# Sparse attention's threshold search: three steps and sixteen candidates in place of six and eight

## The chip, the cores and the metric

The kernel runs on 1 core of one Trainium2 chip. The metric is the device time of one execution in microseconds. The kernel before took 1660.41 us (median of 3 runs, 1655.26 to 1664.9). Its engines are TensorE (PE; its weight loads are PEld), VectorE (DVE), ScalarE (ACT), GpSimd (POOL) and SyncE (SP), which issues most transfers. Each has its own instruction stream; they wait for each other by semaphores.

## The reference

Two transformer layers with adaLN modulation are computed one after the other on an input of 4 x 1024 x 128 floats. Layer 0 is causal attention and a top-2 mixture of 8 experts. Layer 1 fuses dense attention (16 heads of 8) with a sparse attention, then has a feed-forward part, and a top-2 mixture of experts with a capacity. The change lies in the sparse attention of layer 1. There each of the 4 x 1024 rows of scores keeps only its largest fifth, 204 of 1024:

```
Q = src @ Qp_w.T + Qp_b
K = src @ Kp_w.T + Kp_b
V = src @ Vp_w.T + Vp_b
QK = einsum('bqr,bkr->bqk', Q, K) / sqrt(64)
aw = softmax(QK, axis=-1)
kk = max(1, int(s * 0.2))                  # s = 1024: 204
topv, topi = top_k(aw, kk)
sparse_attn = zeros_like(aw).at[bi, si, topi].set(topv)
sparse_attn = sparse_attn / (sum(sparse_attn, axis=-1) + 1e-09)
sparse_output = einsum('bqk,bkd->bqd', sparse_attn, V)
fused = sig * dense_output + (1 - sig) * sparse_output
```

## The kernel before

The program runs stage after stage: layer 0's attention (`front`), its experts (`experts0`), the projections of layer 1 (`combine_and_project`), both attentions of layer 1 together (`attend`, L2157), two repairs that run only if a flag is set (`heads_again`, `sparse_again`), and `tail` with the rest. Only `attend` and its constants are touched.

`attend` runs 16 groups: for each of 4 batches (`over_batches`: the first batch written out, the others in a loop of each engine) 4 groups of four heads. In a group, 32 steps `n` of dense attention go through: TensorE makes a block of scores (`score`, L2414), ScalarE takes its exponential (L2388), TensorE multiplies it by the values into `pv_ps` (`values`, L2431). A group also treats two tiles `t` (0 and 1) of 128 rows of the sparse attention, as side work that sits at fixed steps: after step `PE_AT[i]` on TensorE and after step `ACT_AT[i]` on ScalarE. The side work on TensorE goes through one PSUM bank pair, `misc`, in this order within a group:

- step 0 and 4, `sparse_scores` (L2451): scores of tile 0 and 1 of this group
- step 8, `turn_out` (L2458): transposes the previous group's dense output `pv`
- step 11, `turn_weights` (L2465) and step 15, `sparse_values` (L2472): transposes the previous group's weights of tile 0, then multiplies them by the sparse values
- step 19 and 23: the same for tile 1.

Each use waits until the use before it has been read (`misc_used`). ScalarE has `rows_excess` (a sum of the positive scores of a row) of tile 0 and 1 at steps 3 and 8, `rows_exp` (the exponentials `e` of the sparse scores) at 14 and 22, and `keep_turned` (the transposed weights out of `misc`) at 12 and 20.

VectorE works through one sequence a group, written out in `body`, with no steps of its own; it meets the others by semaphores alone:

1. `weigh` of the previous group's tile 0 (below)
2. `keep_scores` of tile 0: copies the sparse scores out of `misc` into `s` (L2525), and releases `misc` (L2527)
3. `keep_pv`: waits for the last `values` of the previous group and copies `pv_ps` to `pv` (L2521)
4. `weigh` of the previous group's tile 1
5. `keep_scores` of tile 1, which releases `misc` for `turn_out`
6. `start_search` of tile 0 (L2571), `heads_out` (L2535 to L2550), `start_search` of tile 1
7. six steps of `search`, with `keep_out` (L2557: the previous group's sparse output of tile 0 or 1 out of `misc`) behind the steps `DVE_AT`, that is the second and the fifth.

The search looks for a threshold `at` for each row, such that a count of scores at or above it is near 204. `start_search` sets it from `rows_excess` under the assumption of a bell-shaped distribution and counts over the row of 1024. A step of `search` moves `at` by the count's distance from `AIM`, times `gain` and a factor of `TRUST`, and counts again (L2586, once for each tile). `weigh` then masks out what is at or above the threshold (L2596), takes the 8 largest of the rest with MAX8 (L2598), picks the one that is the 204th of the row (L2601), and zeroes the exponentials below it (L2607). This is exact if the count lies between `IN_MIN` = 197 and `IN_MAX` = 203 and nothing is tied with the 204th; `doubts` checks this for all rows at the end of the stage, and sets a flag otherwise. With the flag set, `sparse_again` finds the 204 largest of each row by 25 rounds of MAX8 and match_replace, and one more MAX8, for all 32 tiles.

Of the kernel before, what the change touches and what calls it, by code (L numbers as in the profile page):

```python
# [15 lines left out]
P = 128  # L16
# [86 lines left out]
def bc(ap, n):  # L103

    return ap.unsqueeze(1).to_broadcast([ap.shape[0], n, ap.shape[1]])
# [2030 lines left out]
        a.clear_sems()  # L2136


SEARCH = 7

TRUST = (0.85, 0.8, 0.5, 0.5, 0.35, 0.35)
IN_MIN, IN_MAX = TOP - 7, TOP - 1
AIM = 0.5 * (IN_MIN + IN_MAX)

Z_TOP, DENSITY, MEAN_EXCESS = 0.8416, 0.2800, 0.3989423
# [5 lines left out]

PE_AT = (0, 4, 8, 11, 15, 19, 23)
ACT_AT = (3, 8, 14, 22, 12, 20)
DVE_AT = (1, 4)


def attend(nc, g, f, scratch):  # L2157
# [10 lines left out]
    with ExitStack() as ctx:  # L2168
# [23 lines left out]
        gain = a.sb("gain", [P, len(TRUST), 2])  # L2192
        count = a.sb("count", [P, 2])
        off = a.sb("off", [P, 2])
        square = a.sb("off_squared", [P, 2])
        near = a.sb("near", [P, 2, 8])
        order = a.sb("order", [P, 8])
        pick = a.sb("pick", [P, 8])
        rank = a.sb("rank", [P, 2])
        cut = a.sb("cut", [P, 2])  # L2200
        nears = a.sb("nears", [P, TILES, 8])
        nearer = a.sb("nearer", [P, TILES, 8])
        ranks = a.sb("ranks", [P, TILES])
        cuts = a.sb("cuts", [P, TILES])
        wrong = a.sb("wrong", [P, TILES])
# [51 lines left out]
        with nc.Block() as block:  # L2257
# [43 lines left out]
            @block.gpsimd  # L2301
            def _(pool):

                def stage_values(b, group):
                    if group >= 2:

                        pool.wait_ge(pv_done, (b * GROUPS + group - 1) * NT)
                    pool.tensor_copy(  # L2308
                        v_pad[:, group % 2, :, :, 0:DH],
                        f.v[:, bass.ds(b * NT, NT), group * 32 : group * 32 + 32].rearrange("p n (h d) -> p n h d", d=DH),  # L2310
                    ).then_inc(v_staged, 1)

                def stage_keys(b):
                    pool.tensor_copy(keys[:], f.sparse_k[:, bass.ds(b, 1), :].rearrange("p b t -> p (b t)")).then_inc(keys_staged, 1)

                stage_keys(0)
                pool.iota(order[:], pattern=[[1, 8]], base=1, channel_multiplier=0, allow_small_or_imprecise_dtypes=True).then_inc(const_ready, 1)
                for k, part in enumerate(TRUST):
                    pool.memset(trust[:, k, :], part / (T * T * DENSITY * MEAN_EXCESS)).then_inc(const_ready, 1)
                pool.wait_ge(const_ready, 1 + len(TRUST))  # L2320
                stage_values(0, 0)
                pool.wait_ge(v_staged, 1)
                f.pads(pool, 1, pads_ready, 0)
                pool.tensor_tensor(gated[:], g.mods[1][:, :, GA * C : GA * C + C], bc(g.row("L1_attn_ln2_b"), B), ALU.mult).then_inc(gated_ready, 1)
                pool.wait_ge(gated_ready, 1)

                def gate(b, last):
                    rows = g.x[:, bass.ds(b * NT, NT), :]
                    pool.tensor_tensor(rows, rows, gated[:, bass.ds(b, 1), :].to_broadcast([P, NT, C]), ALU.add)
                    if not last:  # L2330
                        pool.wait_ge(misc_made, use(b, LAST, 1))
                        stage_keys(b + 1)
                    pool.wait_ge(pv_done, (b + 1) * GROUPS * NT)

                for group in range(1, GROUPS):
                    stage_values(0, group)
                gate(0, False)
                with pool.Fori(1, B - 1) as b:
                    for group in range(GROUPS):
                        stage_values(b, group)  # L2340
                    gate(b, False)
                for group in range(GROUPS):
                    stage_values(B - 1, group)
                gate(B - 1, True)
# [172 lines left out]
            def _(dve):  # L2517
# [55 lines left out]

                def search(step, k):

                    step(dve.tensor_scalar(off[:], count[:], -AIM, None, ALU.add))
                    step.settle()
                    step(dve.tensor_tensor(square[:], off[:], off[:], ALU.mult))
                    step(dve.tensor_tensor(off[:], off[:], gain[:, k, :], ALU.mult))
                    step.settle()  # L2580
                    step(dve.scalar_tensor_tensor(out=off[:], in0=square[:], scalar=(AIM - IN_MIN + 0.5) ** 2, in1=off[:], op0=ALU.is_gt, op1=ALU.mult))
                    step.settle()
                    step(dve.tensor_tensor(at[:], at[:], off[:], ALU.add))
                    step.settle()
                    for t in range(2):
                        step(dve.tensor_scalar(junk[:], s[:, t, :], at[:, t : t + 1], None, ALU.is_ge, ALU.add, accum_out=count[:, t : t + 1]))  # L2586
                        step.settle()

                def weigh(step, b, group, t):

                    one = slice(t, t + 1)
                    half = group % 2
                    if t == 0:
                        step(dve.tensor_scalar(rank[:], count[:], -1.0, float(TOP), ALU.mult, ALU.add))
                    dve.wait_ge(sparse_exp, (b * GROUPS + group) * 2 + t + 1)
                    step(dve.scalar_tensor_tensor(out=junk[:], in0=s[:, t, :], scalar=at[:, one], in1=e[:, t, :], op0=ALU.is_lt, op1=ALU.mult))  # L2596
                    step.settle()
                    step(dve.max(near[:, t, :], junk[:]))  # L2598
                    step.settle()
                    step(  # L2600
                        dve.scalar_tensor_tensor(  # L2601
                            out=pick[:], in0=order[:], scalar=rank[:, one], in1=near[:, t, :], op0=ALU.is_equal, op1=ALU.mult, accum_out=cut[:, one]
                        )
                    )
                    step.settle()
                    step(
                        dve.scalar_tensor_tensor(  # L2607
                            out=e[:, t, :], in0=e[:, t, :], scalar=cut[:, one], in1=e[:, t, :], op0=ALU.is_ge, op1=ALU.mult, accum_out=w_sum[:, half, one]
                        )
                    )  # L2610
                    if t == 1:

                        tiles = bass.ds(b * NT + 2 * group, 2)
                        step(dve.tensor_copy(nears[:, tiles, :], near[:]))
                        step(dve.tensor_copy(ranks[:, tiles], rank[:]))
                        step(dve.tensor_copy(cuts[:, tiles], cut[:]))
                        step.settle()

                        step(dve.scalar_tensor_tensor(out=w_sum[:, half, :], in0=z[:], scalar=1e-9, in1=w_sum[:, half, :], op0=ALU.mult, op1=ALU.add))
                        step.settle()  # L2620
                        dve.reciprocal(w_sum[:, half, :], w_sum[:, half, :]).then_inc(w_ready, 1)
                        dve.wait_ge(w_ready, b * GROUPS + group + 1)
                    else:
                        step.settle()

                def doubts(step):

                    step(dve.tensor_scalar(wrong[:], ranks[:], float(TOP - IN_MAX), None, ALU.is_lt))
                    step(dve.tensor_scalar(tied[:], ranks[:], 1.0, None, ALU.add))
                    step.settle()  # L2630
                    step(dve.scalar_tensor_tensor(out=wrong[:], in0=ranks[:], scalar=float(TOP - IN_MIN), in1=wrong[:], op0=ALU.is_gt, op1=ALU.max))
                    step(dve.tensor_tensor(nearer[:], bc(order[:], TILES), tied[:].unsqueeze(2).to_broadcast([P, TILES, 8]), ALU.is_equal))
                    step.settle()
                    step(dve.tensor_tensor(nearer[:], nearer[:], nears[:], ALU.mult))
                    step.settle()
                    step(dve.reduce_max(tied[:], nearer[:], AX.X))
                    step.settle()
                    step(dve.tensor_tensor(tied[:], tied[:], cuts[:], ALU.is_equal))
                    step.settle()
                    step(dve.scalar_tensor_tensor(out=tied[:], in0=cuts[:], scalar=0.0, in1=tied[:], op0=ALU.is_gt, op1=ALU.mult))  # L2640
                    step.settle()
                    step(dve.tensor_tensor(wrong[:], wrong[:], tied[:], ALU.max))
                    step.settle()
                    step(dve.reduce_max(f.doubt[:, 1:2], wrong[:], AX.X))
                    step.settle()
# [1104 lines left out]
```

## Time and profile before

| | |
|---|---|
| time of the profiled execution | 1658.42 us |
| its span | 1656.3 us |
| mean granted TensorE clock | 0.879 of full speed |
| median of 3 runs | 1660.41 us |
| stage `attend` in the trace | about 577 to 1299 us |
| PE, DVE, ACT, POOL busy | 1265.6, 1048.5, 950.7, 420.5 us |

The profile is of one execution. "Busy" is time in which an engine executes an instruction; waits, branches and semaphore instructions aren't counted. The granted clock says which share of 2.4 GHz TensorE had. A number in brackets behind an instruction of the timeline is the idle time of its engine before it, and the arrow names what ended it. The engine name with a q (DVEq) stands for that engine's sequencer, here a semaphore instruction. All times are in us from the start of the span.

### The profile page before, as it was taken

The numbers are of one execution on the slowest core, as the hardware profiler recorded it, in microseconds if no ns is written. First come the engines' busy times: TensorE is split into PE (matmuls) and PEld (weight loads), VectorE is DVE, ScalarE is ACT, GpSimd is POOL, SyncE is SP. The second block draws the span as 40 slices with busy tenths as digits, with TensorE's granted clock in tenths as the row PEclk, the third lists the DMA queues.
The fourth block names the chain that finished last, engine by engine and source line by source line (L and its number), as shares of the span: only waits on it lengthen the run. The fifth ranks groups of instructions, "written<-read, shape, count | busy, mean of one in ns | idle before, by whom it ended". The sixth has DMA issues, their size and how long they took to land. (4 is left out here: it accounts for less than half of the span.)

```text
span 1656.3 us, 26717 instructions
## 1 busy us (share of the span) xinstructions
PE 1265.6 (76%) x8120; PEld 791.6 (48%) x8121; DVE 1048.5 (63%) x2933; ACT 950.7 (57%) x1407; POOL 420.5 (25%) x462
## 2 busy tenths in 40 slices
PE   6996459588686689899989898989998596664551
PEld 4875458577683323333333333333333574663551
DVE  5563425446367578888888888888888286430212
ACT  4663313123255388888878788878887185432330
POOL 5255670633329210000000000000000004345333
PEclk9998678898789789999999999999999697776875
DMA  8600122221225622222222222221200221112222
GB/s 263 188 4 23 40 67 59 60 71 56 59 59 195 186 40 33 33 37 36 33 35 37 37 35 36 37 37 31 32 17 4 87 71 42 42 34 73 72 55 67
DMA packets 114780, 100.39 MB, mean 61 GB/s; under 512 B 10882, under 2 KB 99424, under 8 KB 114656
## 3 DMA queue, kind: packets, MB, share of 16 engines
q1 hardware_dynamic: 101256, 78.64, 20.0%
q0 software_dynamic: 8192, 16.79, 3.5%
q10 hardware_dynamic: 5208, 3.43, 0.8%
q8 instruction: 63, 1.03, 0.3%
q14 instruction: 61, 0.50, 0.1%
HBM read 54.51 MB, written 44.30 MB: 60 GB/s over the span
## 5 line engine op out<-in xcount | busy, mean ns | idle before, releaser
L2388 ACT ACTIVATE probs<-scores_ps 128x1024 f32<-128x1024 f32 x512 | 504.7, 1027 | 100.3 <-PE scores_ps L2414 96.7
L2414 PE MATMUL scores_ps<-q_pack,k_pack 64*128 64x512 f32 x1024 | 243.1, 499 | 58.0 <-ACT probs L2388 37.2
L2431 PE MATMUL pv_ps<-probs,v_pad 128*32 128x512 f32 x2048 | 284.4, 629 | 1.1 <-ACT probs L2388 1.1
L2414 PEld LDWEIGHTS scores_ps<-q_pack,k_pack 64*128 64x128 f32 x1024 | 97.8, 188 | 347.5 <-ACT probs L2388 267.7
L2586 DVE TENSOR_SCALAR_CACHE_REDUCE junk<-sparse_scores,at 128x1024 f32<-128x1024 f32 x192 | 245.6, 1279 | 6.9
L1401 PE MATMUL up_ps_experts<-x_t_experts,up_weights_now_experts 128*128 128x128 f32 x752 | 115.6, 303 | 71.8 <-DVE up_weights_now_experts L1308 46.9
L1379 ACT ACTIVATE hidden_experts<-pre_experts 128x512 f32<-128x512 f32 x94 | 59.3, 631 | 187.6 <-remote 76.1
L1401 PEld LDWEIGHTS up_ps_experts<-x_t_experts,up_weights_now_experts 128*128 128x128 f32 x752 | 102.5, 212 | 77.9 <-DVE up_weights_now_experts L1308 53.3
L2308 POOL COPY v_pad<-v 128x256 f32<-128x256 f32 (+1 forms) x16 | 6.3, 403 | 458.6 <-PE pv_ps L2431 458.5
L1313 DVE TENSOR_TENSOR pre_experts<-up_ps_experts,weights_t 128x512 f32<-128x512 f32 x94 | 64.6, 687 | 73.5 <-remote 37.3
L1408 PE MATMUL down_ps_experts<-weights_t,hidden_experts 128*128 x736 | 104.3, 288 | 0.0
L1408 PEld LDWEIGHTS down_ps_experts<-weights_t,hidden_experts 128*128 128x128 f32 x736 | 97.2, 206 | 0.0
L3182 POOL DMA_INDIRECT expert_rows_dram<-expert_input_tail,send_to_tail x64 | 63.0, 984 | 129.7 <-DVE send_to_tail L3318 111.4
L3329 DVE TENSOR_SCALAR expert_out_t_tail<-down_ps_tail,weights_t,columns_tail 128x160 f32<-128x160 f32 x32 | 14.2, 442 | 128.7 <-remote 77.7
L3495 ACT ACTIVATE hidden_tail<-up_ps_tail,weights_t 128x160 f32<-128x160 f32 x128 | 41.2, 394 | 90.8 <-remote 54.3
L3194 POOL DMA_INDIRECT picked_tail<-expert_rows_dram,pick_from_tail x64 | 60.7, 949 | 83.3 <-DMA expert_rows_dram<-expert_rows_now_tail 47.8
L3630 PE MATMUL down_ps_tail<-hidden_tail,down_tail 128*128 128x160 f32 x256 | 51.2, 354 | 32.7 <-DVE expert_out_t_tail L3329 16.3
L2431 PEld LDWEIGHTS pv_ps<-probs,v_pad 128*32 128x32 f32 x2048 | 41.1, 110 | 71.0 <-issue 67.5
L1322 DVE TENSOR_TENSOR y_rows_experts<-down_ps_experts,down_bias 128x128 f32<-128x128 f32 x92 | 26.6, 289 | 69.7 <-remote 27.6
L2472 PE MATMUL misc_ps<-sparse_v,sparse_w_t 128*128 (+1 forms) x512 | 67.4, 286 | 2.2 <-ACT sparse_w_t L2365 2.2
L3620 PE MATMUL up_ps_tail<-x_t_tail,up_tail 128*128 128x160 f32 x256 | 50.1, 342 | 23.5 <-ACT hidden_tail L3495 20.0
L153 POOL DMA_INDIRECT expert_rows_dram<-expert_input,pick x64 | 62.6, 979 | 19.8 <-issue 18.3
(396 smaller groups left out, 2350.5 us busy)
## 6 DMA issues: line engine op xcount, KB each, us to landing
q_pack<-q_pieces_dram SPq DMA_DIRECT2D x120, 64.0 KB
k_pack<-k_pieces_dram SPq DMA_DIRECT2D x120, 64.0 KB
expert_rows_dram<-zeros SPq DMA_DIRECT2D x1, 6400.0 KB, 22.2
x_rows_experts<-expert_rows_dram SPq DMA_DIRECT2D x25, 256.0 KB
expert_rows_dram<-y_rows_experts SPq DMA_DIRECT2D x46, 128.0 KB
q_pieces_dram<-q_pieces_prep SPq DMA_DIRECT2D x8, 512.0 KB, 3.6
k_pieces_dram<-k_pieces_prep SPq DMA_DIRECT2D x8, 512.0 KB, 4.0
expert_rows_dram<-zeros SPq DMA_DIRECT2D x1, 2560.0 KB, 17.8
```

What stands on the lines that cost most here:

```text
L153: pool.indirect_dma_start(self.rows, bass.IndirectOffsetOnAxis(ap=g.pick0[:, b, k, n : n + 1], axis=0), self.h[:, b * NT + n, :], None).th ...
L1313: dve.tensor_tensor(pre[:, k % 2], up_ps[k % 2][:], up_bias(e).unsqueeze(2).to_broadcast([P, FC, P]), ALU.add).then_inc(pre_ready, 1)
L1379: act.activation(hidden[:, k % 2], pre[:, k % 2], ACT.Gelu).then_inc(hidden_ready, 1)
L1401: ins = pe.matmul(up_ps[k % 2][:, c, :], up_now[:, k % UNROLL, c, :], x_t[:, k % UNROLL, :], start=True, stop=True)
L1408: ins = pe.matmul(down_ps[k % 2][:, 0:C], hidden[:, k % 2, c, :], down_w(e, c), start=(c == 0), stop=(c == FC - 1))
L2388: act.activation(probs[:, kt % 2, 2 * pair : 2 * pair + 2, c * 512 : c * 512 + 512], scores_ps[n % 2][:].rearrange("p (h t) -> p h t", h=2 ...
L2414: ins = pe.matmul(scores_ps[n % 2][:, head * 512 : head * 512 + 512], k_pack[group % 2][rows, pair, kt * P : kt * P + P].bitcast(F32R), q_ ...
L2431: ins = pe.matmul(pv_ps[32 * j : 32 * j + 32, c, :], v_pad[:, group % 2, kt, j, :], probs[:, kt % 2, j, c * 512 : c * 512 + 512], start=(k ...
L2472: ins = pe.matmul(misc[:, 0:C], w_t[:, n, :], f.sparse_v[:, bass.ds(b * NT + n, 1), :].rearrange("p n c -> p (n c)"), start=(n == 0), stop ...
L2586: step(dve.tensor_scalar(junk[:], s[:, t, :], at[:, t : t + 1], None, ALU.is_ge, ALU.add, accum_out=count[:, t : t + 1]))
L3182: pool.indirect_dma_start(expert_rows.rows, bass.IndirectOffsetOnAxis(ap=send_to[:, b, k, n : n + 1], axis=0), n3[:, b % 3, n, :], None).t ...
L3194: pool.indirect_dma_start(picked[:, b % 3, k, n, :], None, expert_rows.rows[0 : B * SLOTS, :], bass.IndirectOffsetOnAxis(ap=pick_from[:, b ...
```

## The change

The search takes three steps in place of six (`SEARCH` counts one more than the steps). The two small instructions that squared the distance and the one that stopped a row's search when it was near enough are gone: a step now moves `at` always, by one fused instruction. `weigh` takes sixteen candidates in place of eight, by match_replace (which overwrites the eight found with -1) and a second MAX8, so the accepted counts are 189 to 203. The `keep_out` of tile 0 and 1 stand behind the first and second step in place of the second and fifth. `PE_AT` and `ACT_AT` are as they were. Constants and small buffers are sized accordingly.

```diff
-SEARCH = 7
-
-TRUST = (0.85, 0.8, 0.5, 0.5, 0.35, 0.35)
-IN_MIN, IN_MAX = TOP - 7, TOP - 1
+SEARCH = 4
+NEAR = 16
+
+TRUST = (0.85, 0.8, 0.5)
+IN_MIN, IN_MAX = TOP - (NEAR - 1), TOP - 1
 AIM = 0.5 * (IN_MIN + IN_MAX)
...
 PE_AT = (0, 4, 8, 11, 15, 19, 23)
 ACT_AT = (3, 8, 14, 22, 12, 20)
-DVE_AT = (1, 4)
+DVE_AT = (0, 1)
...
-        near = a.sb("near", [P, 2, 8])
-        order = a.sb("order", [P, 8])
-        pick = a.sb("pick", [P, 8])
+        near = a.sb("near", [P, 2, NEAR])
+        order = a.sb("order", [P, NEAR])
+        pick = a.sb("pick", [P, NEAR])
...
                 def search(step, k):
 
-                    step(dve.tensor_scalar(off[:], count[:], -AIM, None, ALU.add))
-                    step.settle()
-                    step(dve.tensor_tensor(square[:], off[:], off[:], ALU.mult))
-                    step(dve.tensor_tensor(off[:], off[:], gain[:, k, :], ALU.mult))
-                    step.settle()
-                    step(dve.scalar_tensor_tensor(out=off[:], in0=square[:], scalar=(AIM - IN_MIN + 0.5) ** 2, in1=off[:], op0=ALU.is_gt, op1=ALU.mult))
+                    step(dve.scalar_tensor_tensor(out=off[:], in0=count[:], scalar=-AIM, in1=gain[:, k, :], op0=ALU.add, op1=ALU.mult))
                     step.settle()
                     step(dve.tensor_tensor(at[:], at[:], off[:], ALU.add))
...
                     step.settle()
-                    step(dve.max(near[:, t, :], junk[:]))
+                    step(dve.max(near[:, t, 0:8], junk[:]))
+                    step.settle()
+                    step(dve.match_replace(junk[:], near[:, t, 0:8], junk[:], -1.0))
+                    step.settle()
+                    step(dve.max(near[:, t, 8:NEAR], junk[:]))
                     step.settle()
```

## Rows read from the trace of the kernel before

**Rows 1.** The page: busy time of each engine; TensorE's clock in 40 slices.
```profile
PE 1265.6 (76%) x8120; PEld 791.6 (48%) x8121; DVE 1048.5 (63%) x2933; ACT 950.7 (57%) x1407; POOL 420.5 (25%) x462
...
PEclk9998678898789789999999999999999697776875
```

**Rows 2.** The costliest groups: line, operation, count; busy us, mean ns; idle before.
```profile
L2388 ACT ACTIVATE probs<-scores_ps 128x1024 f32<-128x1024 f32 x512 | 504.7, 1027 | 100.3 <-PE scores_ps L2414 96.7
...
L2586 DVE TENSOR_SCALAR_CACHE_REDUCE junk<-sparse_scores,at 128x1024 f32<-128x1024 f32 x192 | 245.6, 1279 | 6.9
```

**Rows 3.** Waits of the attention stage: us in total, times, longest.
```profile
PE misc_ps L2458 <- DVEq L2527: 30.5, 15, 3.2
...
DVE pv L2521 <- PE pv_ps L2431: 18.6, 16, 1.4
...
DVE sparse_scores L2525 <- PE misc_ps L2451: 11.9, 13, 3.4
```

**Rows 4.** Timeline of VectorE, boundary of two groups: start, duration, instruction, idle before.
```profile
701.46 1.28 DVE L2596 SCALAR_TENSOR_TENSOR junk<-sparse_scores,at,sparse_exp 128x1024 f32<-128x1024 f32 x1
702.77 1.23 DVE L2598 MAX8 near<-junk 128x8 f32<-128x1024 f32 x1
704.04 0.23 DVE L2601 SCALAR_TENSOR_TENSOR pick<-order,rank,near 128x8 f32<-128x8 f32 x1
...
706.49 1.23 DVE L2525 TENSOR_SCALAR_CACHE_REDUCE sparse_scores<-misc_ps 128x1024 f32<-128x1024 f32 x1 [0.89 <-PE misc_ps L2451]
...
709.32 1.23 DVE L2521 COPY pv<-pv_ps 128x1024 f32<-128x1024 f32 x1 [1.29 <-PE pv_ps L2431]
710.46 1.28 DVE L2596 SCALAR_TENSOR_TENSOR junk<-sparse_scores,at,sparse_exp 128x1024 f32<-128x1024 f32 x1
...
715.26 1.22 DVE L2525 TENSOR_SCALAR_CACHE_REDUCE sparse_scores<-misc_ps 128x1024 f32<-128x1024 f32 x1
```

**Rows 5.** Timeline of TensorE around `turn_out`, in two of the groups.
```profile
714.17 0.90 PE L2414 MATMUL scores_ps<-q_pack,k_pack 64*128 64x512 f32 x4
716.60 1.09 PE L2458 MATMUL misc_ps<-ident,pv 128*128 128x128 f32 x8 [1.53 <-DVEq L2527]
...
845.28 1.97 PE L2458 MATMUL misc_ps<-ident,pv 128*128 128x128 f32 x8 [3.18 <-DVEq L2527]
```

**Rows 6.** Timeline of VectorE: four of the 16 copies of `pv`, first and last among them.
```profile
621.59 1.23 DVE L2521 COPY pv<-pv_ps 128x1024 f32<-128x1024 f32 x1 [1.28 <-PE pv_ps L2431]
...
750.93 1.23 DVE L2521 COPY pv<-pv_ps 128x1024 f32<-128x1024 f32 x1 [0.94 <-PE pv_ps L2431]
...
882.62 1.23 DVE L2521 COPY pv<-pv_ps 128x1024 f32<-128x1024 f32 x1 [1.42 <-PE pv_ps L2431]
...
1279.18 1.23 DVE L2521 COPY pv<-pv_ps 128x1024 f32<-128x1024 f32 x1 [0.74 <-PE pv_ps L2431]
```

**Rows 7.** Timeline of VectorE: one step of the search and the start of the next.
```profile
678.43 0.17 DVE L2576 TENSOR_SCALAR off<-count 128x2 f32<-128x2 f32 x1
...
678.90 0.16 DVE L2581 SCALAR_TENSOR_TENSOR off<-off_squared,off 128x2 f32<-128x2 f32 x1
679.10 0.16 DVE L2583 TENSOR_TENSOR at<-at,off 128x2 f32<-128x2 f32 x1
...
681.94 0.17 DVE L2576 TENSOR_SCALAR off<-count 128x2 f32<-128x2 f32 x1
```

**Rows 8.** Timelines of TensorE and VectorE: the sparse products and the second `keep_out`.
```profile
673.44 1.46 PE L2458 MATMUL misc_ps<-ident,pv 128*128 128x128 f32 x8 [2.95 <-DVEq L2527]
...
684.19 2.05 PE L2472 MATMUL misc_ps<-sparse_v,sparse_w_t 128*128 128x128 f32 x16
...
694.88 2.05 PE L2472 MATMUL misc_ps<-sparse_v,sparse_w_t 128*128 128x128 f32 x16
...
697.38 0.35 DVE L2557 SCALAR_TENSOR_TENSOR sparse_out_tile<-misc_ps,w_sum,src_tile 128x128 f32<-128x128 f32 x1
```

**Rows 9.** Timeline of VectorE ahead of the stage: a quick pass of 1024 elements.
```profile
567.80 0.69 DVE L1924 TENSOR_SCALAR shift_rows_prep<-shift_rows_prep 48x1024 int32<-48x1024 int32 x1
```

More of the change, by code:

```diff
@@ L2194, in attend @@
         off = a.sb("off", [P, 2])
-        square = a.sb("off_squared", [P, 2])
-        near = a.sb("near", [P, 2, 8])
-        order = a.sb("order", [P, 8])
-        pick = a.sb("pick", [P, 8])
+        near = a.sb("near", [P, 2, NEAR])
+        order = a.sb("order", [P, NEAR])
+        pick = a.sb("pick", [P, NEAR])
         rank = a.sb("rank", [P, 2])
         cut = a.sb("cut", [P, 2])
-        nears = a.sb("nears", [P, TILES, 8])
-        nearer = a.sb("nearer", [P, TILES, 8])
+        nears = a.sb("nears", [P, TILES, NEAR])
+        nearer = a.sb("nearer", [P, TILES, NEAR])
         ranks = a.sb("ranks", [P, TILES])
@@ L2316, in _ @@
                 stage_keys(0)
-                pool.iota(order[:], pattern=[[1, 8]], base=1, channel_multiplier=0, allow_small_or_imprecise_dtypes=True).then_inc(const_ready, 1)
+                pool.iota(order[:], pattern=[[1, NEAR]], base=1, channel_multiplier=0, allow_small_or_imprecise_dtypes=True).then_inc(const_ready, 1)
                 for k, part in enumerate(TRUST):
@@ L2631, in doubts @@
                     step(dve.scalar_tensor_tensor(out=wrong[:], in0=ranks[:], scalar=float(TOP - IN_MIN), in1=wrong[:], op0=ALU.is_gt, op1=ALU.max))
-                    step(dve.tensor_tensor(nearer[:], bc(order[:], TILES), tied[:].unsqueeze(2).to_broadcast([P, TILES, 8]), ALU.is_equal))
+                    step(dve.tensor_tensor(nearer[:], bc(order[:], TILES), tied[:].unsqueeze(2).to_broadcast([P, TILES, NEAR]), ALU.is_equal))
                     step.settle()
```

## The prediction

> **What bounds the kernel now.** I read the page first: no engine is full over the span (TensorE 76%, VectorE 63%, ScalarE 57%), so the sum of busy time settles nothing [rows 1]. The change lies in the attention stage, so I then read the groups of that stage alone. There ScalarE's exponentials hold 512 x 1.027 us, and the search's counting passes hold 192 x 1.279 us on VectorE [rows 2]. Third, the table of waits: fifteen times, once for each group of heads after the first, TensorE stands idle before the transposes of `turn_out` (L2458) until VectorE has released the bank `misc` (L2527), 30.5 us in sum, 2.0 us each [rows 3]. VectorE in turn waits 16 times, 18.6 us in sum, for the last product with the values before it may copy `pv` (L2521), and some half microsecond before it copies the new scores (L2525) [rows 3]. Each of the two waits for the other, once a group.
>
> The timeline shows the ring. From the copy of `pv` at 709.32, VectorE runs without a pause: the copy, `weigh` of tile 1 (its mask at 710.46, and on), then `keep_scores` of tile 1 at 715.26, whose end releases `misc` [rows 4]. TensorE had ended its work at 714.17 + 0.90 = 715.07, stood 1.53 us, and began `turn_out` at 716.60 [rows 5]. So one half of the period is a VectorE chain of 716.60 - 709.32 = 7.28 us. The other half is TensorE and ScalarE work from `turn_out` to the next `pv`: 750.93 - 716.60 = 34.33 us where TensorE's clock stayed at its high level, 882.62 - 845.28 = 37.34 us where the stand before was 3.18 us and the matmuls that followed took nearly twice their time (eight transposes 1.97 us for 1.09 us) [rows 5, 6]. The copies of `pv` run from 621.59 to 1279.18, fifteen periods of 43.84 us [rows 6]. What VectorE does between `turn_out` and the next copy of `pv` (all counting passes) lies beside the second half and sets nothing, as long as it ends in time.
>
> **The change part by part.**
>
> Fewer, shorter steps. A step takes 681.94 - 678.43 = 3.51 us, of it 0.67 us from its first instruction to the start of the addition to `at`, 678.43 to 679.10 [rows 7]. One fused instruction takes the place of those four, and by the spacing of two dependent small operations, 678.90 to 679.10, it costs some 0.20 us, so a step becomes 3.04 us. Per group this removes 3 x 3.51 + 3 x 0.47 = 11.9 us from VectorE.
>
> Sixteen candidates. Each of the two `weigh` of a group gains a match_replace and a second MAX8. MAX8 goes by 704.04 - 702.77 = 1.27 us from its start to that of the next instruction [rows 4]. match_replace isn't in this trace. The nearest row is a one-pass 128x1024 operation that writes its result, the mask at 702.77 - 701.46 = 1.31 us [rows 4]; it also has eight values to load first, for which I take one more small operation, 0.08 us. Low end: 0.69 us, the quickest 1024-wide pass that I found on VectorE (48 partitions) [rows 9]. High end: two passes, 2.62 us. The extra per `weigh` is thus 1.27 + 1.39 = 2.66 us, between 1.96 and 3.89. I take 2.66, because its nearest row is of the same shape, tile and engine. So a group adds 5.3 us, and VectorE's work falls by 6.6 us.
>
> The row supports one pass (1.28 us for 1024 elements). The Trainium skill, "Vector Engine (DVE) Microarchitecture Reference", 3.9, describes the replacement as a clearing step and then one streaming step behind a separate load of the eight values; by it the extra is the 2.66 us taken, by a second pass over the row it would be 3.89.
>
> Where these stand. The 11.9 us leave the covered half. They can't be used early: `keep_out` for tile 0 moves from behind the second step to behind the first, and for tile 1 from behind the fifth to behind the second, while TensorE gives their inputs at unchanged places, 686.24 (12.8 us after `turn_out` at 673.44) and 696.93 [rows 8]. VectorE is in order: the last step, the next `weigh` of tile 0 and everything after it wait behind the second `keep_out`. VectorE was there at 697.38 in the trace, only 0.45 us after its input [rows 8]. So the gain is 0.4 us there and 0.47 us in the one step that is left behind it; the rest becomes idle time, about 10 us a group.
>
> `weigh` of tile 0 adds 2.66 us. Net 2.66 - 0.87 = 1.8 us later at `keep_scores` of tile 0, which had 0.89 us of slack [rows 4]; it ends 0.9 us later, within the 1.29 us that VectorE then waited for `pv` [rows 4]. Cost 0; at the high end of match_replace it overruns by some 0.7 us a group.
>
> `weigh` of tile 1 stands between the copy of `pv` and the release of `misc`, where nothing covers it. TensorE is already idle and ScalarE's `rows_excess` of tile 1 waits for the same scores, so `turn_out` starts 2.66 us later in each of 15 groups: 39.9 us, between 29.4 and 58.4.
>
> At the end of the stage the copy of `pv` at 1279.18 had 0.74 us of slack and no `keep_scores` in front: 1.8 - 0.7 = 1.1 us late, and `weigh` of tile 1 another 2.66 us before the heads' output: 3.7 us.
>
> TensorE's clock. The stand before `turn_out` grows from 1.5 to 3.2 us to 4.2 to 5.9 us. Of the two stretches compared above, the one after 1.53 us kept its clock, and in the one after 3.18 us it was at 1.2 GHz and `pv` took 3.01 us longer [rows 5, 6]. The second half is on average at most 43.84 - 7.28 = 36.6 us [rows 4 to 6], between the two, so most groups already pay part of it. I take 0.65 us more a group, most of the way to 37.34: 10 us. The ends are 0 (the stand's length changes nothing) and 15 x 1.0 = 15 us (all pay the whole).
>
> By these rows 10 us is an interpolation. The Trainium skill, "TensorE: Matmul & The Clock Gate", Part 1, speaks against the change: an idle array drops to 1.2 GHz and gets its clock back only after sustained work. By that rule every group restarts low and the term is near 15 us, by the row after 1.53 us it would be 0.
>
> Startup: three memsets of two columns fewer and a slightly longer iota on GpSimd, 0. The wider `nears` copy and `pick` add about 0.02 us a group, 0. The stores and loads wait for the same semaphores as before, 0.
>
> Sum: 39.9 + 3.7 + 10 = 53.6 us on the profiled execution's own 1658.42 us, so 1712. That execution lies 2 us under the median of the runs, 1660.41 us, so I predict **1713 us**.
>
> **Rivals.**
>
> A: match_replace takes two passes. The operation isn't in the profile, so nothing there excludes it; against it speaks that MAX8, also a selection over the whole row, takes no more than one pass [rows 4]. 58.4 + 15 x 0.7 + 6 + 12 = 87 us: **1747 us**.
>
> B: faster. VectorE as the bound: it idles only 0.89 + 1.29 us around the copy of the scores and that of `pv` [rows 4] in a group of 43.8, so a lighter VectorE would free the ring. This would show if the passes of `weigh` 1 got cheaper or started earlier. It decides from the point where the release of `misc` comes before 715.07 instead of 716.5; then the 30.5 us of stands go, and the time is **1630 us**. Against it: what got lighter lies behind another instruction, and the chain of 7.28 us only gains instructions.
>
> C: no change. The longer stand might be absorbed, if ScalarE ran behind TensorE at `turn_out` by more than 2.66 us. Both wait for the same copy of the scores, so there is no such reserve: **1660 us**.
>
> D: the search misses. With three steps some row may end outside the counts 189 to 203; a flag then starts the exact search over all 32 tiles, 25 rounds of MAX8 and match_replace: 32 x 25 x 2.7 us = 2.2 ms more, **3900 us**. I worked the recurrence through on the reference's inputs: counts per row of 1024 scores start between 181 and 232 and end after three steps between 192 and 201 for all 4096 rows. So it should not occur.
>
> **How the numbers follow.** Forecast 0.80; A 0.11; B 0.03; C 0.04; D 0.02. For the forecast alone 1695 to 1725. The range for 8 in 10 takes in the low end of match_replace without a clock term (1660 + 29 + 4 = 1693) and most of the way to A: 1692 to 1740. Faster by over 0.5% (about what a measurement of this kernel can tell from no change) 0.03, within 0.5% 0.04, slower 0.93.
>
> **What would show it.** The wait of L2458 for L2527 at 15 times about 4.6 us, 65 to 75 us in sum; the copy of `pv` to `turn_out` at 9.9 us; fifteen periods of about 47.2 us; a granted clock of TensorE in the stage lower than before; VectorE's busy time down by about 100 us and its waits at L2557 for TensorE up to some 10 us a group. match_replace at 1.3 us settles A. It is wrong if the chain from `pv` to `turn_out` grows and the period doesn't, or if `keep_pv` no longer waits for TensorE.

## The result and the profile after

The changed kernel takes 1717.6 us (median of 10 runs, 1710.3 to 1723.7) against 1660.3 us before: 1.035 times as long, 95% interval 1.0327 to 1.0373. The profiled execution took 1724.7 us, with a span of 1723.0 us against 1656.3 us. The prediction was 1713 us, with 1692 to 1740 us as its range.

The page's first line answers [rows 1]:

```profile
PE 1291.2 (75%) x8120; PEld 805.8 (47%) x8121; DVE 952.4 (55%) x2453; ACT 951.2 (55%) x1407; POOL 420.7 (24%) x459
```

VectorE lost 96 us of busy time and the kernel still became 57 us longer. TensorE's mean granted clock fell from 0.879 to 0.862. The waits of the attention stage (us in total, times, longest) answer [rows 3]; the last line is from before:

```profile
DVE sparse_out_tile L2557 <- PE misc_ps L2472: 159.7, 26, 7.1
...
PE misc_ps L2458 <- DVEq L2527: 69.6, 15, 5.8
```
```profile
DVE sparse_out_tile L2557 <- PE misc_ps L2472: 15.9, 10, 6.3
```

TensorE's fifteen stands before `turn_out` grew from 30.5 to 69.6 us. VectorE's own wait for the sparse products before `keep_out` was 15.9 us and is 159.7 us now, and 38.2 us more of idle stand there without a releaser in the profile: nearly all the time saved in the search (11.9 us a group, 190 us in 16 groups) is there, as idle time.

VectorE's timeline from the second `keep_out` of a group to the release of `misc` (start, duration, instruction, idle before) answers [rows 4] and the last of [rows 8]:

```profile
994.77 0.35 DVE L2557 SCALAR_TENSOR_TENSOR sparse_out_tile<-misc_ps,w_sum,src_tile 128x128 f32<-128x128 f32 x1 [7.05 <-PE misc_ps L2472]
...
999.71 1.23 DVE L2593 MAX8 near<-junk 128x8 f32<-128x1024 f32 x1
1000.98 0.09 DVE L2595 MATCH_VALUE_LOAD junk<-near,junk 128x8 f32 x1
1001.05 1.21 DVE L2595 MATCH_REPLACE8 junk<-near,junk 128x1024 f32<-128x1024 f32 x1
1002.30 1.23 DVE L2597 MAX8 near<-junk 128x8 f32<-128x1024 f32 x1
1003.56 0.23 DVE L2600 SCALAR_TENSOR_TENSOR pick<-order,rank,near 128x16 f32<-128x16 f32 x1
...
1007.12 1.22 DVE L2521 COPY pv<-pv_ps 128x1024 f32<-128x1024 f32 x1 [0.29 <-PE pv_ps L2431]
...
1010.83 0.09 DVE L2595 MATCH_VALUE_LOAD junk<-near,junk 128x8 f32 x1
1010.91 1.21 DVE L2595 MATCH_REPLACE8 junk<-near,junk 128x1024 f32<-128x1024 f32 x1
...
1015.77 1.23 DVE L2525 TENSOR_SCALAR_CACHE_REDUCE sparse_scores<-misc_ps 128x1024 f32<-128x1024 f32 x1 [0.15 <-DVE w_sum L2620]
```

The second `keep_out` stood 7.05 us for its input. From there all runs without pause, and the copy of `pv` still waited 0.29 us for TensorE, so the longer `weigh` of tile 0 cost nothing here. From the copy to the release nothing waits for another engine, and the chain is longer by what was added.

TensorE's timeline in the same group and, as in [rows 5], in one more:

```profile
1017.12 1.97 PE L2458 MATMUL misc_ps<-ident,pv 128*128 128x128 f32 x8 [4.24 <-DVEq L2527]
1019.01 0.79 PE L2414 MATMUL scores_ps<-q_pack,k_pack 64*128 64x512 f32 x2
1019.74 1.93 PE L2431 MATMUL pv_ps<-probs,v_pad 128*32 128x512 f32 x8
...
872.11 1.97 PE L2458 MATMUL misc_ps<-ident,pv 128*128 128x128 f32 x8 [5.78 <-DVEq L2527]
```

The chain (from the copy of `pv` to `turn_out`) is 1017.12 - 1007.12 = 10.00 us in this group. Eight transposes then take 1.97 us where [rows 5] had 1.09 us behind a stand of 1.53 us. The line of all 128 transposes says how common that became (duration in ns, least/median/most): first before, then after.

```profile
L2458 PE MATMUL misc_ps<-ident,pv x128: 272/273/477, 628.9 to 1281.3; 128*128 128x128 f32 x128
```
```profile
L2458 PE MATMUL misc_ps<-ident,pv x128: 272/421/477, 635.8 to 1345.8; 128*128 128x128 f32 x128
```

The copies of `pv`, first and last, answer [rows 6]:

```profile
625.88 1.22 DVE L2521 COPY pv<-pv_ps 128x1024 f32<-128x1024 f32 x1 [1.29 <-PE pv_ps L2431]
...
1343.62 1.23 DVE L2521 COPY pv<-pv_ps 128x1024 f32<-128x1024 f32 x1 [0.72 <-PE pv_ps L2431]
```

That makes fifteen periods of 47.85 us in place of 43.84. I took the ring apart in all fifteen groups of both traces, at the copy of `pv` and the start of `turn_out`:

| mean of 15 groups, us | before | after | difference x 15 |
|---|---|---|---|
| chain, copy of `pv` to `turn_out` | 7.79 | 10.39 | 39.0 |
| second half, `turn_out` to the next copy | 36.05 | 37.46 | 21.1 |
| stand of TensorE before `turn_out` | 2.03 | 4.64 | |

Together these are 60 us of the 66.7 us between the spans. Of the rest, 3.9 us had been lost before the stage began, in code that didn't change: GpSimd's first instruction of the stage starts at 576.23 before and 580.13 after, and anywhere from 574.5 to 582.1 in the traces of the experiments below. Some 2 us come at the stage's end.

The second half grew with the time that TensorE spent at the lower clock. From the granted clock of each of the fifteen periods, it ran at 1.2 GHz for some 46 us of them before (in twelve periods) and for some 104 us after (in all fifteen).

### The profile page after: what moved, and what is told of

It is laid out like the page before. It is cut to its first block and busy times, and to the rows that moved or that the text cites. A ratio compares the mean times of both kernels' runs of the same rounds, so it can differ in the third digit from the quotient of the medians.

```text
span 1723.0 us, 26234 instructions
## 1 busy us (share of the span) xinstructions
PE 1291.2 (75%) x8120; PEld 805.8 (47%) x8121; DVE 952.4 (55%) x2453; ACT 951.2 (55%) x1407; POOL 420.7 (24%) x459
## 5 line engine op out<-in xcount | busy, mean ns | idle before, releaser
L2431 PE MATMUL pv_ps<-probs,v_pad 128*32 128x512 f32 x2048 | 292.1, 645 | 1.1 <-ACT probs L2388 1.1
L2581 DVE TENSOR_SCALAR_CACHE_REDUCE junk<-sparse_scores,at 128x1024 f32<-128x1024 f32 x96 | 122.8, 1279 | 3.6
L2557 DVE SCALAR_TENSOR_TENSOR sparse_out_tile<-misc_ps,w_sum,src_tile 128x128 f32<-128x128 f32 x32 | 11.2, 351 | 197.9 <-PE misc_ps L2472 159.7
L2458 PE MATMUL misc_ps<-ident,pv 128*128 128x128 f32 x128 | 30.6, 418 | 71.2 <-DVEq L2527 69.6
L3193 POOL DMA_INDIRECT picked_tail<-expert_rows_dram,pick_from_tail x64 | 60.8, 950 | 83.7 <-DMA expert_rows_dram<-expert_rows_now_tail 47.2
```

The source lines that it names most:

```text
L2431: ins = pe.matmul(pv_ps[32 * j : 32 * j + 32, c, :], v_pad[:, group % 2, kt, j, :], probs[:, kt % 2, j, c * 512 : c * 512 + 512], start=(k ...
L3193: pool.indirect_dma_start(picked[:, b % 3, k, n, :], None, expert_rows.rows[0 : B * SLOTS, :], bass.IndirectOffsetOnAxis(ap=pick_from[:, b ...
```

## The experiments

The cuts of the edits are against the kernel after unless said otherwise; "..." marks what is left out, and remarks behind # are not in the code.

**Three steps alone** undoes the candidates:

```diff
-NEAR = 16
+NEAR = 8
...
-                    step(dve.match_replace(junk[:], near[:, t, 0:8], junk[:], -1.0))
-                    step.settle()
-                    step(dve.max(near[:, t, 8:NEAR], junk[:]))
-                    step.settle()
```

> Three steps with keep_out behind the first and second, but eight candidates (for a few rows the 204th is then not among them, and the flag of the repair ignores that). Theory 'ring' (only the VectorE chain from the copy of pv to the release of misc counts, the counting passes lie beside TensorE's work): chain 7.3 to 7.5 us as before, stand before turn_out 1.6 us as before, time 1657 to 1662 us, though VectorE is 12 us a group lighter. Rival 'VectorE is the bound' (a lighter VectorE frees the ring): 1600 to 1635 us.

Measured: 1661.7 us, ratio 1.002 (0.9997 to 1.0042). Its waits in the stage:

```profile
DVE sparse_out_tile L2557 <- PE misc_ps L2472: 147.7, 26, 7.1
...
PE misc_ps L2458 <- DVEq L2527: 30.4, 15, 3.2
```

The stand of TensorE is as before to 0.1 us, and the time taken from VectorE is idle in front of `keep_out`. In the window from 700 to 1200 us VectorE is busy for 308.6 us against 433.7 us before. Of over a quarter less work nothing reaches the end: the rival "VectorE is the bound" falls for the kernel as ordered.

**Sixteen candidates alone** keeps the search of before (six steps, `DVE_AT = (1, 4)`) and adds the four lines above.

> Six steps as before, sixteen candidates as after. Theory 'ring': chain 10.0 us, stand 4.2 to 5.8 us, the same time as after, 1715 to 1722 us: three more steps cost nothing, VectorE reaches the copy of pv at about 35.2 us behind turn_out where TensorE takes 37. Rival 'VectorE is the bound': 12 us a group more than after, over 1800 us.

Measured: 1728.7 us, ratio 1.0404 (1.0385 to 1.0423), 11 us more than after by the medians and 4 us more between the two profiled executions. The expectation missed by 7 us. The copy of `pv` no longer waits for TensorE there, and the stands are longer than in the changed kernel, 77.1 for 69.6 us (line numbers here are one higher):

```profile
PE misc_ps L2459 <- DVEq L2528: 77.1, 15, 5.8
...
PE pv_ps L2432 <- DVE pv L2522: 1.7, 10, 0.2
```

So the three steps that the change removes are worth something, 4 to 11 us, once `weigh` is longer. With both, VectorE comes late to the copy: in eleven of the fifteen groups the stand is 0.7 to 1.0 us longer than the chain explains. This is far from the 173 us by which VectorE's busy time differs from the changed kernel's.

**The pair in one tile's `weigh` only**, with three steps, is the experiment on place: the same two operations, 2.6 us a group, once in the covered half and once in the chain. The four lines stand behind a condition:

```diff
+                    if t == 0:      # the other kernel: t == 1
                         step(dve.match_replace(junk[:], near[:, t, 0:8], junk[:], -1.0))
                         step.settle()
                         step(dve.max(near[:, t, 8:NEAR], junk[:]))
                         step.settle()
```

> After, but match_replace and the second MAX8 only in weigh of tile 0 (for tile 1 the ranks above 8 find no candidate, so its cut is wrong for them). Theory 'ring': tile 0's weigh lies in the covered half, so chain 7.3 to 7.5 us and 1658 to 1664 us. Rival 'the added work costs by its amount': half of the 57 us, 1689 us.

> After, but match_replace and the second MAX8 only in weigh of tile 1 (tile 0's cut is wrong for ranks above 8). Theory 'ring': this one stands in the chain, so chain 10.0 us, stand 4.2 to 5.8 us, and the time of after, 1713 to 1719 us. Rival 'the added work costs by its amount': 1689 us.

Measured: in tile 0 1663.5 us, ratio 1.002 (1.0008 to 1.0032); in tile 1 1717.6 us, ratio 1.0356 (1.0335 to 1.0378), the median of the whole change. The waits for the release of `misc`, first with the pair in tile 0, then in tile 1:

```profile
PE misc_ps L2458 <- DVEq L2527: 31.2, 15, 3.2
```
```profile
PE misc_ps L2458 <- DVEq L2527: 69.7, 15, 5.8
```

The same work costs 54 us more in the one place than in the other, and in tile 0 it costs 2 us against the three steps alone. "By its amount" is out. In the two traces the chain has 39 us of it (10.41 for 7.83 us a group) and the second half 16 us (37.24 for 36.17 us).

**TensorE kept at work in the stand.** What the chain doesn't explain, 21 us, I had put down to the clock. To test it, TensorE repeats the next score product before it waits for `misc`; the real one comes later and overwrites the same bank.

```diff
+                def keep_warm(b, group, n, times):
+                    kt, pair, c = n // 4, n // 2 % 2, n % 2
+                    after(pe, exp_done, b * PER + group * STEPS + n - 1)
+                    for _ in range(times):
...                          # the two matmuls of score(b, group, n)
                 def turn_out(b, group, number, at=None):
+                    if at:
+                        keep_warm(*at, PE_AT[2] + 1, 8)
                     free(number)
```

> After, with TensorE repeating the next score product eight times (some 3.4 us, results overwritten) in front of turn_out, inside a stand of at least 4.1 us. Theory 'the clock costs what the chain of waits doesn't explain': the chain stays 10.0 us, turn_out and what follows run at 2.4 GHz, so the second half falls from 36.7 to 34.4 us in most groups (from 41.4 to 38.8 at the two loop edges): about 38 us less, 1678 to 1690 us. Rival 'the second half grew for another reason (ScalarE, VectorE late)': 1715 to 1720 us, with the second half unchanged.

Measured: 1688.8 us, ratio to before 1.0198 (1.0173 to 1.0223), where after has 1.035: 25 us less than after by the ratios, 29 us by the medians. The chain is 10.39 us as in the changed kernel, the second half 35.36 us in place of 37.46, and 15 x 2.10 = 31 us. Its TensorE in one group, with the stand that is left:

```profile
998.08 1.09 PE L2475 MATMUL misc_ps<-ident,pv 128*128 128x128 f32 x8 [1.43 <-DVEq L2544]
999.10 0.50 PE L2414 MATMUL scores_ps<-q_pack,k_pack 64*128 64x512 f32 x2
999.53 1.07 PE L2431 MATMUL pv_ps<-probs,v_pad 128*32 128x512 f32 x8
```

More work for TensorE made the kernel faster. The granted clock is the third number from the end of these lines of the window from 700 to 1200 us, for before, after and this kernel:

```profile
700.00:1200.00 500.00, 448.01 (x2904) 178.44 (x2900) 433.67 (x1122) 423.71 (x479) 15.47 (x18) 0.97 0.22 35
```
```profile
700.00:1200.00 500.00, 426.24 (x2684) 171.87 (x2676) 332.73 (x720) 389.72 (x439) 12.36 (x15) 0.93 0.20 31
```
```profile
700.00:1200.00 500.00, 444.74 (x2960) 185.07 (x2964) 353.20 (x770) 404.29 (x457) 12.75 (x16) 0.98 0.20 33
```

Over the fifteen periods TensorE was at 1.2 GHz for 22 us in place of 104. The time lies at the top of the range given, but the 38 us of the forecast were too high: in the three groups where the stand had been longest (5.7 to 5.8 us), 2.9 to 3.0 us of it stayed, and the second half there took 36.0 us.

**The scores first.** If the chain is what counts, it can be cut. `weigh` of tile 1 needs the old scores only for its mask; behind it `keep_scores` may overwrite them.

```diff
                     if prev:
                         keep_pv(step, *prev)
-                        weigh(step, *prev, 1)
+                        mask(step, *prev, 1)
+                    late()                      # keep_scores(step, b, group, 1)
+                    if prev:
+                        weigh(step, *prev, 1)   # MAX8 and on
```

> After, with weigh of tile 1 cut in two: its mask, then keep_scores of tile 1 (which releases misc for turn_out), then the rest of weigh 1. Theory 'ring': the release comes 3.9 us behind the copy of pv, before TensorE asks for it at 5.75 us, so the stand before turn_out goes; the next wait in line is that of turn_weights (L2465) at step 11 for w_ready and heads_out, which VectorE ends at 13.4 us where TensorE asks at 10.1 us: a stand of about 3.3 us there. Per group 4.3 us less stand against 3.3 us new: 1.0 us less and part of the clock's cost, 1680 to 1705 us. Rival 'VectorE's order doesn't matter, its sum does': 1717 us.

Measured: 1688.3 us, ratio 1.0186 (1.0161 to 1.0211). No stand before `turn_out` of a group is left, and the next wait in line is there, 4.0 us a group where 3.3 was expected (the sixteenth, 7.6 us, is at the stage's end, and was there after the change too):

```profile
PE misc_ps L2465 <- DVEq L2548: 68.1, 16, 7.6
```

The stands of the fifteen groups thus fell by 9 us only, from 69.6 to 60.5. With them TensorE's time at 1.2 GHz fell from 104 to 68 us; that this gave the rest of the gain is likely, and not shown apart.

**The ring cut short.** This one also takes away that wait: `heads_out` stands between the second MAX8 and `pick` of tile 1, and `turn_weights` waits for the weights of its own tile alone.

```diff
-                    pe.wait_ge(w_ready, b * GROUPS + group + 1)
+                    pe.wait_ge(w_ready, (b * GROUPS + group) * 2 + t + 1)
...
-                        weigh(step, *prev, 1)
+                        weigh(step, *prev, 1, lambda: heads_out(step, *prev, number))
...                      # in weigh, for each tile, behind the sum of its weights
+                    step(dve.scalar_tensor_tensor(out=w_sum[:, half, one], in0=z[:, one], scalar=1e-9, in1=w_sum[:, half, one], op0=ALU.mult, op1=ALU.add))
+                    step.settle()
+                    dve.sem_inc(w_ready, 1)
```

> As the one with scores first, and also heads_out in the middle of weigh 1 and a release of the weights for each tile of its own, so that turn_weights of tile 0 needs only what VectorE has done by 9.5 us behind the copy of pv, where TensorE asks at 10.1 us. Theory 'ring': no stand of TensorE for VectorE is left, clock high all through; copy of pv to copy of pv 5.75 + 34.4 = 40.2 us in place of 47.8, at the loop edges 44: 1600 to 1620 us, faster than both kernels. Rival 'VectorE becomes the bound': its work of about 36 us a group and the wait for keep_out 1 leave it late at the copy of pv: 1640 to 1660 us.

Measured: 1617.1 us, ratio 0.9746 (0.9719 to 0.9773): faster than both kernels, by some 42 us and 100 us. TensorE and the copies of `pv` in its trace:

```profile
994.29 1.09 PE L2458 MATMUL misc_ps<-ident,pv 128*128 128x128 f32 x8
...
999.97 1.09 PE L2465 MATMUL misc_ps<-ident,sparse_exp 128*128 128x128 f32 x8 [1.31 <-DVEq L2548]
```
```profile
620.52 1.22 DVE L2521 COPY pv<-pv_ps 128x1024 f32<-128x1024 f32 x1 [1.38 <-PE pv_ps L2431]
...
1235.79 1.23 DVE L2521 COPY pv<-pv_ps 128x1024 f32<-128x1024 f32 x1 [0.16 <-PE pv_ps L2431]
```

The period is 41.02 us on average: 44.1 us at the two loop edges, where 44 was expected, and 40.55 us elsewhere, where 40.2 was. Stands of 0.25 to 1.31 us at `turn_weights` are left in nine groups, 6.9 us in sum, and VectorE now waits for TensorE before the copy of `pv` in only 3 of 16, so it is close to being the bound. TensorE was at 1.2 GHz for 4 us of the fifteen periods. What each of the two edits added to the kernel with the scores first was not measured.

**The same order with the search of before.**

> The same reordering with the search of before: six steps, eight candidates. Theory 'ring': the stand goes as well, but VectorE's own work of about 41.6 us a group then sets the period (43.8 before): 1625 to 1635 us; here three steps in place of six would be worth something. Rival 'the search never counts': the same time as the reordered kernel with three steps.

Measured: 1641.4 us, ratio 0.9893 (0.9865 to 0.9922), 24 us slower than with three steps and sixteen candidates, and 6 us over the expectation. The period is 42.74 us, and VectorE is busy for 444 of 500 us from 700 to 1200 us. VectorE comes late to both meetings: TensorE stands 23.9 us in 16 waits at `turn_weights`, and waits for the copy of `pv` eleven times.

```profile
PE pv_ps L2431 <- DVE pv L2521: 2.5, 11, 0.4
```

In this order the change pays, 24 us; in the order of before it costs 57.

## Why the prediction was right

The ring. Predicted: chain 9.9 us, stands of about 4.6 us and 65 to 75 us in sum, periods of about 47.2 us. Measured: 10.39 us on average, 69.6 us in sum, 47.85 us. The growth of the chain, 2.60 us for 2.66, was right; its level was not, since 7.28 us was one of the shortest chains of before and their mean 7.79. The chain is 9.9 to 10.1 us in eleven groups and 11.3 to 11.5 in the other four, before the change 7.3 to 7.5 and 8.7 to 8.9. In those four the mask takes 2.7 to 2.8 us for 1.28, while GpSimd has an addition (L2329, 2.37 us): in one group the addition starts at 861.07 and the mask at 861.72. No run takes the addition away. That the chain and not VectorE's sum sets the time is shown by the two kernels with the pair in one tile, and by the kernels with the chain cut.

match_replace takes about as long as one pass: 0.09 us for the load and 1.21 us, where the mask takes 1.28; with the MAX8 the extra is 2.60 us, for 2.66 taken. Rival A is out. The Trainium skill's account of it, "Vector Engine (DVE) Microarchitecture Reference", 3.9, a clearing step and one streaming step behind a separate load of the eight values, agrees with the two rows.

The removed steps gave nothing: three steps alone measured 1.002. The idle time went where it was said, in front of `keep_out`: 5.19 and 7.05 us in one group, 12 us where about 10 were foretold.

`weigh` of tile 0 at no cost: shown by the pair in tile 0 (1.002, where its own amount would be 39 us). The slack left at the copy of `pv`, 0.29 us in the group above, is as thin as the 0.4 us worked out. (The reading "some half microsecond" before the copy of the scores was off: [rows 3] has 11.9 us in 13 waits, 0.9 us each. The sum used 0.89.)

The clock is the term that was mis-sized: 10 us taken, 0 to 15 as its bounds. Measured are 21 us between the two profiled executions and 16 us between those with the pair in one tile; the 57 us between the medians, less 39 and 2, leave 16 as well. The mechanism was right, as the kernel kept at work shows. The size failed in two ways. For the second half of before I used the upper bound 36.6 us; taken group by group it was 36.05. And the high end, "all pay the whole", counted 37.34 us for every group, while at the two edges of the batch loop, where TensorE stands another 2.8 us for its own instructions, the second half went from 38.9 and 38.2 to 41.5 and 41.3 us. The two groups compared in the prediction weren't typical either: before the change three more stands of about 3 us were followed by second halves of 35.9 to 36.0 us, and outside the loop edges no other second half was over 36.1 us. The Trainium skill ("TensorE: Matmul & The Clock Gate", Part 1) says that an idle array drops to 1.2 GHz; the trace agrees, since all stands are now over 4.1 us and behind each of them the eight transposes take 1.97 us, at a granted clock of 0.50. The prediction's reading of it, that every group restarts low, was nearer than the row after the short stand.

The end of the stage cost about 2 us, for 3.7 foretold. The 3.9 us lost before the stage belong to the one execution: the profiled run lies 7 us above the median, the one before 2 us below it. The sum as written, 1660.4 + 53.6, gives 1714 us; 1713 was put down. That the forecast came within 5 us of 1717.6 is in part luck, as the end of the stage was taken 2 us too high and the clock some 6 us too low.

Rival B failed at its condition: the release of `misc` never came earlier until the order was changed. C failed since ScalarE had no reserve: its waits for the copied scores (L2352) grew from 5.8 us in 4 waits to 44.5 us in 15. D did not occur: `sparse_again` doesn't run in the trace.

## What to carry to other kernels

Before making an engine's work lighter, find the instructions between what it waits for and what it releases: only those are in the ring, as long as the rest ends in time. Here 12 us a group taken outside it gave nothing, and 2.6 us added inside it cost 3.8 us a group with the clock. Ask of work in the ring which part the release really needs: moving one copy ahead of a selection, and letting two later releases come earlier, took some 100 us off the changed kernel with nearly the same arithmetic. Only in that order did the change pay.

## What the runs showed of the hardware that I had not expected

- Even short stands were followed by a lower clock. Before the change, two stands of 1.53 and 1.64 us were followed by second halves of 34.33 and 34.53 us at a granted clock of 1.00 throughout, and other stands of 1.52 and 1.64 us by second halves of 35.87 and 36.02 us with a stretch at 1.2 GHz in them. Which one it will be can't be read from the stand's length. In the ring cut short, with stands of at most 1.31 us inside the loop of groups, the clock fell in one period alone, at a loop edge, behind a stand of 2.64 us.
- Products whose results nobody uses can pay: 16 matmuls a group, in time that TensorE had to stand anyway, took 25 to 29 us off.
